# Keys of a quantised attention: two float32r parts and paired heads instead of three bf16 parts

## The chip, the cores and the metric

The kernel runs on the eight cores of one Trainium2 chip. Each core computes one of the eight batch rows, 256 tokens by 512 features, with its own copy of every weight; the cores exchange nothing. The metric is the device time of the slowest core in microseconds (us). A core has five engines that run beside each other and are ordered by semaphores alone: TensorE (PE, matrix products; its loads of the stationary operand are shown apart as PEld), VectorE (DVE), ScalarE (ACT), GpSimd (POOL) and the queue that issues DMA transfers (SP).

## The reference

The program is one decoder layer of three blocks, each followed by a layer norm: a cross attention with fake quantisation, a second attention with fp8 steps, and a block that joins a third attention with a feed-forward part. The change lies in the first block:

```python
def _fq_sym(x, axis):
    s = jnp.maximum(jnp.max(jnp.abs(x), axis=axis, keepdims=True) / 127.0, 1e-08)
    q = jnp.clip(jnp.round(x / s), -127.0, 127.0) * s
    return x + jax.lax.stop_gradient(q - x)
H, hd = (NUM_HEADS, HEAD_DIM)                      # 16 heads of 32
q = (x @ Wq + bq).reshape(1, B * N, H, hd)         # 256 queries on a core
kv = (cond @ Wkv + bkv).reshape(1, -1, 2, H, hd)   # 256 keys, shared by all cores
...
q = _fq_sym(q * scale, axis=-1); k = _fq_sym(k, axis=-1); v = _fq_sym(v, axis=2)
attn = jax.nn.softmax(jnp.einsum('bhqd,bhkd->bhqk', q, k).astype(jnp.float32), axis=-1)
attn = _fq_unsigned(attn, axis=-1)
out = jnp.einsum('bhqk,bhkd->bhqd', attn, v)
return out @ Wp + bp
```

The quantised queries are integers from -127 to 127 with one scale per token and head. The quantised keys are such integers times their scale, which differs from key to key, so the kernel multiplies it in before the scores. A key is then a float32 number that no single bf16 number holds.

## The kernel before

The function `first_attention` is one block of hand-ordered programs, one per engine; nothing reorders them. The order written in the code is the order on each engine, and a wait holds up everything that is behind it on its engine.

**Keys.** `keys()` on PE projects the 256 keys in two tiles of 128 rows (j = 0, 1) into two PSUM banks. DVE adds the bias, finds the range of each head, scales, rounds and clips both tiles (L724 to L748). Then the two tiles part. For j = 0, DVE multiplies the scale back in (L740) and cuts each key into three bf16 parts: `part_k(0, a)` casts (L757), `rest_k(0, a)` subtracts what was cast (L765), three casts and two subtractions, with the work on the first query tile in between. For j = 1, POOL does the multiplication and the subtractions (L412, L415) and ACT the casts (L628), in turns. The tile `k_part` holds, per row and head, 3 x 32 bf16 numbers.

**Transposes.** `transpose_k(j, i)` on PE (L478) waits for `parts_ready[j]` and turns 8 heads, each 96 columns wide, one transpose per head; four such groups make 32 transposes. ACT copies the groups of j = 0 out of PSUM (L633) and DVE those of j = 1 (L769). The queries are treated alike: `repeat_q(t)` on DVE writes the integers three times side by side in bf16 (L823, L825), `transpose_q(t, i)` turns 8 heads (L496), and ACT copies them (L637). PE does the third block of values, `values(2)`, between the keys' and the queries' transposes, and `values(3)` after the first two scores.

**The softmax loop.** There are 16 visits: two query tiles of 128, and in each 8 pairs of heads. `score(v)` on PE (L536) multiplies the two heads of a pair, 96 rows deep, the three key parts against three copies of the query, and signals `scored`:

```python
for i in range(2):
    h = 2 * g + i
    last = nc.tensor.matmul(s_ps[v % 2][:, i, :], qT[0:96, t, h, :], kT[0:96, h, :], start=True, stop=True)
last.then_inc(scored, 1)
```

DVE takes the maximum (L831) and scales it (L837), ACT exponentiates (L650), DVE rounds the probabilities to integers (L842), PE turns them (L546), ACT copies them (L658) and PE weighs the values (L560). Two score banks alternate, so `score(v)` waits for the exponentials of visit v - 2. Between the visits stand other things: on DVE the quantisation of the values (visits 1 to 4) and of the second query tile (5, 6), on PE the products that fold weights of the third block together (`fold_o` L507, `fold_v` L520), on POOL the split of the output weights (L423 to L427).

**The stage's end.** After the loop PE projects the output (L576), DVE adds the residual and normalises. SP loads the weights for the second stage (L167): two slots of 512 KB early, two more when POOL has split the output weights, and four when `vm_done` says that the last `fold_v` is through. ACT then splits these slots into high and low parts (L228). A barrier of all engines (L93) ends the block, and the next stage begins.

Of the kernel before, what the change touches and what calls it, by code (L numbers as in the profile page):

```python
# [10 lines left out]
ALU = mybir.AluOpType  # L11
# [242 lines left out]
def first_attention(nc, A, x1, W, folded, ident_f, xrow, q_f, affine):  # L254
# [4 lines left out]
    HG, QH = HEADS1 // 2, HEADS1 // 2  # L259
# [6 lines left out]
    with ExitStack() as ctx:  # L266
# [14 lines left out]
        k_f, k_part = m.sb("k_f", [P, 2, D]), m.sb("k_part", [P, 2, HEADS1, 3, HD1], BF16)  # L281
        k_am, k_s, k_r = (m.sb(n, [P, 2, HEADS1]) for n in ("k_am", "k_s", "k_r"))
        kT = m.sb("kT", [P, HEADS1, KEYS], BF16)
# [7 lines left out]
        q_rep = m.sb("q_rep", [P, TILES, HEADS1, 3, HD1], BF16)  # L291
        qT = m.sb("qT", [P, TILES, HEADS1, P], BF16)
# [23 lines left out]
        kT_ps = [[as_heads(o_ps), as_heads(y_ps)], [t[:, :, :].rearrange("p i k -> p (i k)").bitcast(BF16).rearrange(  # L316
            "p (h c) -> p h c", c=P) for t in s_ps]]
        y_ps, o_ps = [y_ps, q_ps[0]], [o_ps, q_ps[1]]
        qT_ps = [[as_heads(q_ps[t]), as_heads(y_ps[0])] for t in range(TILES)]
# [77 lines left out]
        def _(pool):  # L397
# [50 lines left out]
        def _(pe):  # L448
# [76 lines left out]
            def score(v):  # L525
                t, g = v // HG, v % HG
                if g % (HG // 2) == 0:
                    pe.wait_ge(qT_ready, 2 * t + 1 + g // (HG // 2))
                if v == 0:

                    for j in range(2):
                        pe.wait_ge(kT_copied[j], 2)
                wait(pe, exped, v - 1)
                for i in range(2):
                    h = 2 * g + i
                    last = nc.tensor.matmul(s_ps[v % 2][:, i, :], qT[0:96, t, h, :], kT[0:96, h, :], start=True, stop=True)  # L536
                last.then_inc(scored, 1)
# [87 lines left out]
        def _(act):  # L625
            def part_k(a):
                act.wait_ge(k_rest, a + 1)
                nc.scalar.copy(k_part[:, 1, :, a, :], k_f[:, 1, :].rearrange("p (h d) -> p h d", d=HD1)  # L628
                               ).then_inc(k_high if a < 2 else parts_ready[1], 1)
# [41 lines left out]
            for a in range(3):  # L671
                part_k(a)
# [43 lines left out]
        def _(dve):  # L716
# [1663 lines left out]
```

## Time and profile before

| | |
|---|---|
| median of 3 runs | 461.46 us (459.98 to 462.34) |
| profiled execution | 461.56 us |
| its span, slowest core (core 0) | 459.7 us, other cores 452.8 to 457.9 |
| mean granted clock of PE, core 0 | 0.895 of 2.4 GHz |
| PE busy | 373.2 us (81%) |
| DVE busy | 352.6 us (77%) |
| ACT busy | 278.3 us (61%) |
| POOL busy | 179.2 us (39%) |
| PE, scores of the first attention (L536) | 32 matmuls, 8.6 us |

All times inside the program are counted from the start of the span of core 0. The busy share is an average over three stages with different limits, so the rows below come from stretches of the first stage. The clock that PE is granted is 1.00 at 2.4 GHz and 0.50 at 1.2 GHz; a mean in between is a stretch with both.

### The profile page before, as it was taken

The page shows a single profiled execution, that of the slowest core. Times are in us where ns is not written, and L with a number is a line of the kernel's source. Part 1 is how long each engine was busy: PE and PEld are TensorE (multiplying, and loading weights), DVE is VectorE, ACT ScalarE, POOL GpSimd, SP SyncE. Part 2 cuts the span into 40 slices and gives each one's busy share as a digit, 9 for nine tenths or more (in the row PEclk, how much of TensorE's full clock was granted, in tenths as well). Part 3 has the DMA queues.
Part 4 walks back from the last instruction along what each step waited for, and adds up shares of the span by engine and source line. Part 5 has one row for each costly group of instructions (what it writes and reads, how often), then busy time and mean ns, then how long its engine had stood idle before and what let it go on. Part 6 is the DMA issues. An engine that isn't in the chain of part 4 may idle for free. (4 is left out here: it accounts for less than half of the span.)

```text
span 459.7 us, 6967 instructions; the slowest of 8 cores (452.8 to 459.7 us)
## 1 busy us (share of the span) xinstructions
PE 373.2 (81%) x2216; PEld 303.6 (66%) x2216; DVE 352.6 (77%) x830; ACT 278.3 (61%) x640; POOL 179.2 (39%) x205
## 2 busy tenths in 40 slices
PE   3858579923766988999999998979288899999993
PEld 1446368812646766777777675757187888999983
DVE  0696988778978999888779889989766677565762
ACT  1325669577574668676768777977423585665710
POOL 1450770228485325645355422532351000006761
PEclk9997655775777899999999999999879899999998
DMA  7940520135154334152241315325461022073001
GB/s 189 310 165 2 185 92 2 25 160 188 48 179 137 114 117 138 51 179 93 91 139 56 130 58 172 109 93 165 136 218 47 2 93 93 2 268 103 0 1 46
DMA packets 22099, 50.52 MB, mean 110 GB/s; under 512 B 3664, under 2 KB 5248, under 8 KB 22016
## 3 DMA queue, kind: packets, MB, share of 16 engines
q1 hardware_dynamic: 22064, 50.08, 33.4%
q8 instruction: 18, 0.29, 0.3%
q14 instruction: 17, 0.14, 0.1%
HBM read 49.50 MB, written 0.52 MB: 109 GB/s over the span
## 5 line engine op out<-in xcount | busy, mean ns | idle before, releaser
L250 POOL TENSOR_TENSOR sh_w_kv<-sh_raw,sh_w_kv 128x512 fp32r<-128x512 f32 (+1 forms) x48 | 64.4, 1357 | 25.0 <-ACT sh_w_kv L228 24.7
L1102 PE MATMUL at_pq_ps<-sh_w_q,at_xq 128*128 128x512 f32 x128 | 36.4, 432 | 10.7 <-DVE at_xq L1495 7.3
L1306 ACT ACTIVATE at_e<-at_s_ps,at_nmax 128x256 f32<-128x256 f32 x64 | 29.7, 486 | 17.9 <-DVE at_nmax L1552 17.9
L1102 PEld LDWEIGHTS at_pq_ps<-sh_w_q,at_xq 128*128 128x128 f32 x128 | 25.2, 206 | 16.4 <-DVE at_xq L1495 7.7
L1175 PE MATMUL at_s_ps<-at_k_f,at_q_f 128*128 128x256 f32 x128 | 30.9, 385 | 2.0 <-ACT at_e L1306 2.0
L1175 PEld LDWEIGHTS at_s_ps<-at_k_f,at_q_f 128*128 128x128 f32 x128 | 24.6, 194 | 11.8 <-issue 9.2
L1850 POOL TENSOR_TENSOR ff_att<-sh_xn,ff_att 128x512 fp32r<-128x512 f32 x4 | 5.4, 1372 | 68.0 <-ACT ff_att L2127 68.0
L1203 PE MATMUL at_o_ps<-at_pT,at_v_f 128*128 128x512 f32 x64 | 30.1, 593 | 0.0
L1124 PE MATMUL at_pkv_ps<-sh_w_kv,at_xq 128*128 128x256 f32 x128 | 19.9, 315 | 10.9 <-DVE at_kn L1543 10.2
L250 DVE TENSOR_TENSOR sh_w_q<-sh_raw,sh_w_q 128x512 fp32r<-128x512 f32 x24 | 26.3, 1116 | 2.7 <-ACT sh_w_q L228 2.7
L1124 PEld LDWEIGHTS at_pkv_ps<-sh_w_kv,at_xq 128*128 128x128 f32 x128 | 18.2, 218 | 14.2 <-DVE at_kn L1543 13.1
L228 ACT CAST sh_w_kv<-sh_raw 128x512 fp32r<-128x512 f32 x40 | 25.0, 633 | 0.0
L1531 DVE TENSOR_SCALAR at_qn<-at_pq_ps,at_q_mv,at_q_rs 128x128 f32<-128x128 f32 x64 | 21.6, 400 | 2.2 <-POOL at_q_rs L1419 2.2
L228 ACT ACTIVATE sh_w_q<-sh_raw,sh_w_scale 128x512 fp32r<-128x512 f32 x30 | 21.8, 731 | 2.3 <-DMA sh_raw<-in_w_self 2.3
L1415 POOL TENSOR_SCALAR at_q_ve<-at_q_mv 128x4 f32<-128x4 f32 x16 | 3.5, 219 | 47.3 <-DVE at_q_mv L1507 47.2
L1567 DVE TENSOR_SCALAR at_e<-at_e,at_rden 128x256 f32<-128x256 f32 x64 | 21.3, 396 | 0.6
L1192 PE MATMUL at_pT_ps<-sh_ident,at_e 128*128 128x128 f32 x128 | 16.9, 275 | 5.9 <-DVE at_e L1567 3.7
L249 DVE SCALAR_TENSOR_TENSOR sh_w_q<-sh_raw,sh_w_scale,sh_w_q 128x512 fp32r<-128x512 f32 x24 | 19.3, 802 | 2.5 <-PEq L93 2.5
L1192 PEld LDWEIGHTS at_pT_ps<-sh_ident,at_e 128*128 128x128 f32 x128 | 14.3, 141 | 10.2 <-DVE at_e L1567 6.3
L650 ACT ACTIVATE s_e_f<-s_s_ps,s_nmax,s_q_s 128x256 f32<-128x256 f32 x32 | 17.8, 565 | 5.1 <-DVE s_nmax L837 5.0
L1129 PE MATMUL at_pkv_ps<-sh_w_kv,at_c_hi 128*128 128x512 f32 x64 | 20.3, 398 | 0.6 <-DVE at_kn L1543 0.6
L1552 DVE TENSOR_REDUCE at_nmax<-at_s_ps 128x4 f32<-128x1024 f32 x16 | 19.5, 1218 | 1.5 <-PE at_s_ps L1175 1.5
(311 smaller groups left out, 1132.9 us busy)
## 6 DMA issues: line engine op xcount, KB each, us to landing
sh_raw<-in_w_self SPq DMA_DIRECT2D x16, 512.0 KB, 6.2
sh_raw<-in_w_cross SPq DMA_DIRECT2D x16, 512.0 KB, 3.3
sh_raw<-in_wproj SPq DMA_DIRECT2D x16, 512.0 KB, 3.6
sh_raw<-in_w_gu SPq DMA_DIRECT2D x16, 512.0 KB, 3.9
sh_raw<-in_w_down SPq DMA_DIRECT2D x8, 512.0 KB, 4.3
sh_raw<-in_wqk SPq DMA_DIRECT2D x4, 512.0 KB, 3.2
sh_raw<-in_wkv SPq DMA_DIRECT2D x4, 256.0 KB, 7.3
sh_raw<-in_wq SPq DMA_DIRECT2D x4, 256.0 KB, 7.5
```

What stands on the lines that cost most here:

```text
L228: last = nc.scalar.mul(hi, src, scale) if scale is not None else nc.scalar.copy(hi, src)
L250: if scale is not None else ops.tensor_tensor(lo, src, f32(hi), ALU.subtract))
L1102: last = nc.tensor.matmul(pq_ps[j][:, :], xq8[:, 3 * kind, k, j * P:(j + 1) * P], w[:, d % 2, k, :], start=(k == 0 and y == 0), stop=(k == ...
L1124: last = nc.tensor.matmul(pkv_ps[:, cut], xq8[:, 1 + i, k, tok], w[:, d % 2, k, cut], start=(k == 0 and y == 0), stop=(k == KB - 1 and y = ...
L1129: last = nc.tensor.matmul(pkv_ps[:, :], c[:, k, tok], w[:, d % 2, k, :], start=(k == 0 and y == 0), stop=(k == KB - 1 and y == 2))
L1175: last = nc.tensor.matmul(s_ps[:, i, :], q_f[:, d % 2, u, i * P:(i + 1) * P], k_f[:, d % 2, keys], start=True, stop=True)
L1192: last = nc.tensor.transpose(pT_ps[:, kt, i, :], e[u][:, i, kt * P:(kt + 1) * P], ident[:, :])
L1203: last = nc.tensor.matmul(o_ps[:, :, :].rearrange("p h t -> p (h t)"), v_f[:, d % NV, kt, cols], pT[:, kt, :, :].rearrange("p i c -> p (i ...
L1306: last = nc.scalar.activation(e[u][:, i, :], s_ps[:, i, :], ACT.Exp, bias=nmax[u][:, i:i + 1], accum_out=den[u][:, i:i + 1])
L1531: last = nc.vector.tensor_scalar(qn[d % 2][:, j, c], pq_ps[j][:, c], q_mv[:, j, h, 0:1], q_rs[:, j, h:h + 1], ALU.subtract, ALU.mult)
L1552: nc.vector.tensor_reduce(nmax[u][:, :], s_ps[:, :, :], axis=AX.X, op=ALU.max, negate=True).then_inc(max_ready, 1)
L1567: last = nc.vector.tensor_scalar(e[u][:, i, :], e[u][:, i, :], rden[u][:, i:i + 1], None, ALU.mult)
```

## The change

A key is now cut into two float32r parts instead of three bf16 parts: a high one (a cast to float32r) and the rest (one subtraction, which writes straight into the part). Two heads with two parts each fill 2 x 2 x 32 = 128 columns, so one transpose takes a pair of heads, and 16 transposes stand in place of 32. They run in float32 with the float32 identity. The queries are written twice in place of three times. In `score`, the two heads of a pair now stand in rows 0 to 63 and 64 to 127 of the operands, so that the two matmuls use different row tiles of the array, and the second waits until the first is through:

```diff
-        k_f, k_part = m.sb("k_f", [P, 2, D]), m.sb("k_part", [P, 2, HEADS1, 3, HD1], BF16)
+        k_f, k_part = m.sb("k_f", [P, 2, D]), m.sb("k_part", [P, 2, HEADS1, 2, HD1], F32R)
-        kT = m.sb("kT", [P, HEADS1, KEYS], BF16)
+        kT = m.sb("kT", [P, HG, KEYS], F32R)
-        q_rep = m.sb("q_rep", [P, TILES, HEADS1, 3, HD1], BF16)
-        qT = m.sb("qT", [P, TILES, HEADS1, P], BF16)
+        q_rep = m.sb("q_rep", [P, TILES, HEADS1, 2, HD1], F32R)
+        qT = m.sb("qT", [P, TILES, HG, P], F32R)
...
         @block.gpsimd
-            for a in range(2):
-                pool.wait_ge(k_high, a + 1)
-                nc.gpsimd.tensor_tensor(k1, k1, k_part[:, 1, :, a, :], ALU.subtract).then_inc(k_rest, 1)
+            pool.wait_ge(k_high, 1)
+            nc.gpsimd.tensor_tensor(k_part[:, 1, :, 1, :], k1, f32(k_part[:, 1, :, 0, :]), ALU.subtract).then_inc(parts_ready[1], 1)
...
             def transpose_k(j, i):
                 pe.wait_ge(parts_ready[j], 1)
-                for h in range(QH):
-                    last = nc.tensor.transpose(kT_ps[j][i][0:96, h, :],
-                                               k_part[:, j, i * QH + h, :, :].rearrange("p a d -> p (a d)"), ident[:, :])
+                for g in range(QG):
+                    pair = slice(2 * (i * QG + g), 2 * (i * QG + g) + 2)
+                    last = nc.tensor.transpose(kT_ps[j][i][:, g, :], f32(k_part[:, j, pair, :, :]).rearrange("p h a d -> p (h a d)"),
+                                               ident_f[:, :])
...
             def score(v):
                 for i in range(2):
-                    h = 2 * g + i
-                    last = nc.tensor.matmul(s_ps[v % 2][:, i, :], qT[0:96, t, h, :], kT[0:96, h, :], start=True, stop=True)
-                last.then_inc(scored, 1)
+                    r = slice(i * 2 * HD1, (i + 1) * 2 * HD1)
+                    nc.tensor.matmul(s_ps[v % 2][:, i, :], qT[r, t, g, :], kT[r, g, :], start=True, stop=True).then_inc(scored, 1)
+                    if i == 0:
+                        pe.wait_ge(scored, 2 * v + 1)
...
         @block.scalar
-            for a in range(3):
-                part_k(a)
+            high_k()
...
             def copy_q(t, i):
                 act.wait_ge(qT_done, 2 * t + i + 1)
-                nc.scalar.copy(qT[0:96, t, i * QH:(i + 1) * QH, :], qT_ps[t][i][0:96, :, :]).then_inc(qT_ready, 1)
+                nc.scalar.copy(qT[:, t, i * QG:(i + 1) * QG, :], qT_ps[t][i]).then_inc(qT_ready, 1)
...
         @block.vector
+            def high_k(j):
                 kl[j].settle()
-                kl[j](nc.vector.tensor_tensor(k_heads(j), k_heads(j), k_part[:, j, :, a, :], ALU.subtract))
+                kl[j](nc.vector.tensor_copy(k_part[:, j, :, 0, :], k_heads(j)))
+
+            def low_k(j):
+                kl[j].settle()
+                nc.vector.tensor_tensor(k_part[:, j, :, 1, :], k_heads(j), f32(k_part[:, j, :, 0, :]), ALU.subtract
+                                        ).then_inc(parts_ready[j], 1)
...
-                nc.vector.tensor_copy(q_rep[:, t, :, 1:3, :],
-                                      q_rep[:, t, :, 0:1, :].to_broadcast([P, HEADS1, 2, HD1])).then_inc(q_int, 1)
+                nc.vector.tensor_copy(q_rep[:, t, :, 1, :], f32(q_rep[:, t, :, 0, :])).then_inc(q_int, 1)
...
-            part_k(0, 0)
+            high_k(0)
             scale_q(0)
-            rest_k(0, 0)
+            low_k(0)
             round_q(0)
-            part_k(0, 1)
-            rest_k(0, 1)
-            part_k(0, 2)
             repeat_q(0)
```

On DVE, from the first key part (`s_k_part`) to the copies of the second key tile (`s_kT`), this stood in the kernel before; L757 casts a part, L765 subtracts it, L817 and L819 round the queries, L823 and L825 write them (`s_q_rep`):

```order
17 L765 TENSOR_TENSOR s_k_f<-s_k_f,s_k_part 128x512
18 L817 TENSOR_TENSOR sh_xn<-sh_xn,s_q_r 128x512
19 L819 TENSOR_SCALAR sh_xn<-sh_xn 128x512
20 L757 CAST s_k_part<-s_k_f 128x16x32
21 L765 TENSOR_TENSOR s_k_f<-s_k_f,s_k_part 128x512
22 L757 CAST s_k_part<-s_k_f 128x16x32
23 L823 TENSOR_SCALAR s_q_rep<-sh_xn 128x16x32
24 L825 COPY s_q_rep<-s_q_rep 128x16x64
25 L799 TENSOR_TENSOR sh_xn<-s_q_ps,s_bq 128x512
26 L803 TENSOR_REDUCE s_q_am<-sh_xn 128x16
27 L769 COPY s_kT<-s_s_ps 96x8x128 x2
```

And this stands there now (L761 is the one subtraction, L820 and L822 write the queries, L766 copies the keys):

```order
17 L761 TENSOR_TENSOR s_k_part<-s_k_f,s_k_part 128x16x32
18 L814 TENSOR_TENSOR sh_xn<-sh_xn,s_q_r 128x512
19 L816 TENSOR_SCALAR sh_xn<-sh_xn 128x512
20 L820 TENSOR_SCALAR s_q_rep<-sh_xn 128x16x32
21 L822 CAST s_q_rep<-s_q_rep 128x16x32
22 L796 TENSOR_TENSOR sh_xn<-s_q_ps,s_bq 128x512
23 L800 TENSOR_REDUCE s_q_am<-sh_xn 128x16
24 L766 CAST s_kT<-s_s_ps 128x4x128 x2
```

Three instructions are gone between the rounding of the queries and their writing, and the subtraction in row 17 is now the last that the key transposes of the first tile wait for; nothing else on DVE has another place.

On PE, from the first query transposes to the third score pair, with the semaphores that a row waits for, this stood before (`s1_qT_ready`: query copy done; `s1_exped`: exponentials done; L461 is a block of values):

```order
44 L496 MATMUL s_q_ps<-s_ident,s_q_rep 96x128 [waits s1_kT_copied0,s1_q_int]
45 L496 MATMUL s_q_ps<-s_ident,s_q_rep 96x128 x7
46 L536 MATMUL s_s_ps<-s_kT,s_qT 128x256 [waits s1_kT_copied1,s1_kT_copied0,s1_qT_ready]
47 L536 MATMUL s_s_ps<-s_kT,s_qT 128x256
48 L496 MATMUL s_y_ps<-s_ident,s_q_rep 96x128 [waits s1_kT_copied0,s1_q_int]
49 L496 MATMUL s_y_ps<-s_ident,s_q_rep 96x128 x7
50 L536 MATMUL s_s_ps<-s_kT,s_qT 128x256 x2
51 L461 MATMUL s_pT_ps<-s_cT,sh_raw 128x256 x4
52 L536 MATMUL s_s_ps<-s_kT,s_qT 128x256 [waits s1_exped]
53 L536 MATMUL s_s_ps<-s_kT,s_qT 128x256
```

And this stands there now:

```order
44 L498 MATMUL s_q_ps<-sh_ident,s_q_rep 128x128 [waits s1_kT_copied0,s1_q_int]
45 L498 MATMUL s_q_ps<-sh_ident,s_q_rep 128x128 x3
46 L538 MATMUL s_s_ps<-s_kT,s_qT 128x256 [waits s1_kT_copied1,s1_kT_copied0,s1_qT_ready]
47 L538 MATMUL s_s_ps<-s_kT,s_qT 128x256 [waits s1_scored]
48 L498 MATMUL s_y_ps<-sh_ident,s_q_rep 128x128 [waits s1_kT_copied0,s1_q_int]
49 L498 MATMUL s_y_ps<-sh_ident,s_q_rep 128x128 x3
50 L538 MATMUL s_s_ps<-s_kT,s_qT 128x256
51 L538 MATMUL s_s_ps<-s_kT,s_qT 128x256 [waits s1_scored]
52 L461 MATMUL s_pT_ps<-s_cT,sh_raw 128x256 x4
53 L538 MATMUL s_s_ps<-s_kT,s_qT 128x256 [waits s1_exped]
54 L538 MATMUL s_s_ps<-s_kT,s_qT 128x256 [waits s1_scored]
```

The order is the same; the transposes are half as many and 128 wide, and the second matmul of each score pair has a wait of its own (`s1_scored`) that it didn't have.

## Rows read from the trace of the kernel before

**Rows 1.** Time order, TensorE: start us, us, line, operation [idle before, releaser].

```profile
33.52 1.09 PE L478 MATMUL s_o_ps<-s_ident,s_k_part 128*96 128x128 bf16 x8 [5.39 <-DVE s_k_part L757]
...
36.96 3.02 PE L461 MATMUL s_pT_ps<-s_cT,sh_raw 128*128 128x256 f32 x8
39.81 0.61 PE L496 MATMUL s_q_ps<-s_ident,s_q_rep 128*96 128x128 bf16 x8
41.52 0.39 PE L536 MATMUL s_s_ps<-s_kT,s_qT 96*128 96x256 bf16 x2 [1.10 <-ACT s_qT L637]
...
42.42 1.89 PE L461 MATMUL s_pT_ps<-s_cT,sh_raw 128*128 128x256 f32 x8
```

**Rows 2.** Stretch, length, busy us of PE, PEld, DVE, ACT, POOL; clock, DMA, GB/s.

```profile
28.00:33.50 5.50, 0.13 (x1) 0.00 (x0) 5.40 (x8) 1.36 (x3) 3.66 (x3) 0.89 0.14 57
33.50:38.00 4.50, 4.48 (x35) 4.31 (x36) 3.46 (x7) 1.92 (x2) 0.00 (x0) 0.50 0.02 4
50.00:66.00 16.00, 10.74 (x78) 7.89 (x79) 14.16 (x26) 10.14 (x27) 14.82 (x14) 0.50 0.26 95
66.00:84.00 18.00, 18.00 (x129) 16.37 (x128) 15.21 (x42) 15.51 (x43) 1.39 (x6) 0.50 0.15 58
```

**Rows 3.** Time order, ScalarE, 25 to 90 us.

```profile
40.46 1.01 ACT L637 COPY s_qT<-s_q_ps 96x1024 bf16<-96x1024 bf16 x1 [3.90 <-PE s_q_ps L496]
...
79.53 0.58 ACT L664 CAST s_xT_hi<-s_y_ps 128x512 fp32r<-128x512 f32 x1
```

**Rows 4.** Time order, VectorE, 25 to 43 us.

```profile
27.12 1.15 DVE L812 TENSOR_SCALAR s_q_r<-s_q_r 128x16 f32<-128x16 f32 x1
28.19 0.68 DVE L765 TENSOR_TENSOR s_k_f<-s_k_f,s_k_part 128x512 f32<-128x512 f32 x1
...
31.86 0.41 DVE L757 CAST s_k_part<-s_k_f 128x512 bf16<-128x512 f32 x1
...
33.38 0.42 DVE L823 TENSOR_SCALAR s_q_rep<-sh_xn 128x512 bf16<-128x512 f32 x1
...
36.35 0.69 DVE L769 COPY s_kT<-s_s_ps 96x1024 bf16<-96x1024 bf16 x1 [0.77 <-PE s_s_ps L478]
37.20 0.69 DVE L769 COPY s_kT<-s_s_ps 96x1024 bf16<-96x1024 bf16 x1 [0.17 <-PE s_s_ps L478]
...
38.37 0.17 DVE L812 TENSOR_SCALAR s_q_r<-s_q_r 128x16 f32<-128x16 f32 x1
41.95 0.69 DVE L831 TENSOR_REDUCE s_mx<-s_s_ps 128x2 f32<-128x512 f32 x1 [3.41 <-PE s_s_ps L536]
```

**Rows 5.** Waits of SP's queue: who waited for whom, us, times, longest.

```profile
SPq L167 <- PE s_o_ps L520: 22.8, 1, 22.8
```

**Rows 6.** Time order, GpSimd, 25 to 43 us.

```profile
27.09 1.15 POOL L415 TENSOR_TENSOR s_k_f<-s_k_f,s_k_part 128x512 f32<-128x512 f32 x1 [0.73 <-ACT s_k_part L628]
28.20 3.46 POOL L418 TENSOR_TENSOR sh_x<-sh_x,s_bp 128x512 f32<-128x512 f32 x2
```

**Rows 7.** Time order, TensorE, 66 to 90 us.

```profile
67.58 0.59 PE L536 MATMUL s_s_ps<-s_kT,s_qT 96*128 96x256 bf16 x2
67.96 0.63 PE L546 MATMUL s_pT_ps<-s_ident_h,s_p_q 128*128 128x128 f16 x4
...
75.69 1.09 PE L568 MATMUL s_y_ps<-sh_ident,s_o_f 128*128 128x128 f32 x4
...
89.00 0.60 PE L568 MATMUL s_q_ps<-sh_ident,s_o_f 128*128 128x128 f32 x4
```

**Rows 8.** Time order, TensorE, last attention, 345 to 347 us.

```profile
345.47 0.40 PE L1927 MATMUL ff_s_ps<-ff_mask,ff_ident_b 128*128 128x128 bf16 x4
345.79 0.63 PE L1922 MATMUL ff_s_ps<-ff_att 32*128 32x256 f32 x12
346.36 0.40 PE L1927 MATMUL ff_s_ps<-ff_mask,ff_ident_b 128*128 128x128 bf16 x4
346.56 0.60 PE L1892 MATMUL ff_pT_ps<-ff_xT,sh_w_q 128*128 128x256 f32 x3
```

More of the change, by code:

```diff
@@ L258, in first_attention @@
     EPS = 1e-5
-    HG, QH = HEADS1 // 2, HEADS1 // 2
+    HG = HEADS1 // 2
+    QG = HG // 2
     STEPS = TILES * HG
@@ L315, in first_attention @@
         as_heads = lambda t: t[:, :].bitcast(BF16).rearrange("p (h c) -> p h c", c=P)
-        kT_ps = [[as_heads(o_ps), as_heads(y_ps)], [t[:, :, :].rearrange("p i k -> p (i k)").bitcast(BF16).rearrange(
-            "p (h c) -> p h c", c=P) for t in s_ps]]
+        as_pairs = lambda t: t[:, :].rearrange("p (g c) -> p g c", c=P)
+        kT_ps = [[as_pairs(o_ps), as_pairs(y_ps)], [as_pairs(t[:, :, :].rearrange("p i k -> p (i k)")) for t in s_ps]]
         y_ps, o_ps = [y_ps, q_ps[0]], [o_ps, q_ps[1]]
-        qT_ps = [[as_heads(q_ps[t]), as_heads(y_ps[0])] for t in range(TILES)]
+        qT_ps = [[as_pairs(q_ps[t]), as_pairs(y_ps[0])] for t in range(TILES)]
         vT_ps = as_heads(o_ps[0])
@@ L494, in transpose_q @@
                 wait(pe, qT_ready, 2 * t)
-                for h in range(QH):
-                    last = nc.tensor.transpose(qT_ps[t][i][0:96, h, :], q_rep[:, t, i * QH + h, :, :].rearrange("p a d -> p (a d)"),
-                                               ident[:, :])
+                for g in range(QG):
+                    pair = slice(2 * (i * QG + g), 2 * (i * QG + g) + 2)
+                    last = nc.tensor.transpose(qT_ps[t][i][:, g, :], f32(q_rep[:, t, pair, :, :]).rearrange("p h a d -> p (h a d)"),
+                                               ident_f[:, :])
                 last.then_inc(qT_done, 1)
@@ L625, in _, with high_k @@
         def _(act):
[L626 to L629, printed above, removed]
+            def high_k():
+                act.wait_ge(k_rest, 1)
+                nc.scalar.copy(k_part[:, 1, :, 0, :], k_f[:, 1, :].rearrange("p (h d) -> p h d", d=HD1)).then_inc(k_high, 1)
             def copy_k(i):
                 act.wait_ge(kT_done[0], i + 1)
-                nc.scalar.copy(kT[0:96, i * QH:(i + 1) * QH, 0:P], kT_ps[0][i][0:96, :, :]).then_inc(kT_copied[0], 1)
+                nc.scalar.copy(kT[:, i * QG:(i + 1) * QG, 0:P], kT_ps[0][i]).then_inc(kT_copied[0], 1)
             def copy_q(t, i):
                 act.wait_ge(qT_done, 2 * t + i + 1)
-                nc.scalar.copy(qT[0:96, t, i * QH:(i + 1) * QH, :], qT_ps[t][i][0:96, :, :]).then_inc(qT_ready, 1)
+                nc.scalar.copy(qT[:, t, i * QG:(i + 1) * QG, :], qT_ps[t][i]).then_inc(qT_ready, 1)
             def bias_v(f):
@@ L824, in repeat_q @@
                 ql.settle()
-                nc.vector.tensor_copy(q_rep[:, t, :, 1:3, :],
-                                      q_rep[:, t, :, 0:1, :].to_broadcast([P, HEADS1, 2, HD1])).then_inc(q_int, 1)
+                nc.vector.tensor_copy(q_rep[:, t, :, 1, :], f32(q_rep[:, t, :, 0, :])).then_inc(q_int, 1)
             def maximum(v):
                 t, h = v // HG, slice(2 * (v % HG), 2 * (v % HG) + 2)
-                dve.wait_ge(scored, v + 1)
+                dve.wait_ge(scored, 2 * v + 2)
                 nc.vector.tensor_reduce(mx[:, t, h], s_ps[v % 2][:, :, :], axis=AX.X, op=ALU.max, negate=True
```

9 lines of the change are left out of this document (1 added, 8 removed).

## The prediction

> **What bounds the kernel now.** I read the clock and the engines by stretch first, then the waits, then the time-ordered rows of each engine around the keys. Only the first stage is touched. In it the reader is to see four things.
>
> First, TensorE (PE) stands and waits for the keys that VectorE (DVE) prepares: 5.39 us idle before the first key transpose [rows 1], so from 33.52 - 5.39 = 28.13. The granted clock is 0.89 on average from 28 to 33.5, so it was full for most of this gap and fell to 1.2 GHz near its end; from 33.5 to 38 it is 0.50 [rows 2], and 8 key transposes take 1.09 us.
>
> Second, behind the transposes everything queues in PE's order: the third block of values (8 matmuls, 3.02 us, where the next block took 1.89), the transposes of the queries, ScalarE's (ACT) copy of them (1.01 us), and the first scores at 41.52 [rows 1, 3]. DVE waited 3.41 us for these and took the first maximum at 41.95 [rows 4].
>
> Third, from 50 to 66 us DVE is busy 14.16 of 16 us, and PE is not the bound: extra work on the values and the second query tile stands between the softmax steps. From 66 to 84 us PE is busy 18.00 of 18.00 us at a granted clock of 0.50, which is 1.2 GHz [rows 2]; there each PE instruction costs its full time.
>
> Fourth, the stage's end hangs on PE: SP holds back the weight loads for the second stage until PE's last folding matmul (L520), a wait of 22.8 us [rows 5]. ACT splits those loads, and the barrier follows. So a shift of PE's loop shifts the loads and the rest of the program; I carry it to the end one for one.
>
> **The change part by part.** DVE loses, per program, one cast, one subtraction and one cast between `round_q(0)` and `repeat_q(0)`. They stand from 31.86 to the start of the next kept operation at 33.38 [rows 4]: -1.52 us. The keys' parts become ready at the subtraction that stands at 28.19 and takes 0.68, so at 28.87; before it was just ahead of PE's start at 33.52.
>
> POOL loses one of its two subtractions (1.15 us at 27.09) and starts its two residual additions (3.46 us) earlier, near 26.4 [rows 6]. DVE is slow wherever they overlap: a scaling of 16 numbers per row took 1.15 us beside the removed subtraction (27.12 to 28.27) [rows 4, 6]. With less POOL work that can save DVE from nothing to 1.1 us, or put the delay ahead of the keys' subtraction instead of behind it: the parts are then ready between 28.9 and 29.9. I take 29.4, and 0.2 saved on DVE.
>
> PE's gap shrinks from 5.39 to about 1.3 us. As the clock held through the first three quarters of the long gap, I take it that it stays at 2.4 GHz over the short one. A float32 transpose group of 4 took 0.60 us at full clock, 1.09 at half [rows 7]: half the transposes at twice the time each, so the type is worth nothing by itself. Spacing at full clock is about 0.11 us, 16 of them 1.8 us: 29.4 to 31.2. Values 1.85: 33.1. Query transposes 0.5: 33.6. ACT's copy of 128x512 float32 by the nearest row 0.58 in place of 1.01 [rows 3]: done at 34.3.
>
> DVE becomes the later side. Its last operation before the key copies ended at 36.35 - 0.77 = 35.58 [rows 4]; less 1.52 and 0.2 it ends at 33.9. Two copies of 0.69 (the same as before: half as many elements, at four bytes; bounds 0.45 and 0.8 each) end at 35.2, and `scale_q(1)`, which before lay in the wait (37.89 to 38.54), now ends at 35.9. First scores at 35.2, out about 0.43 + 0.2 later (below), so the first maximum comes at 35.9 in place of 41.95: **-6.0 us** (bounds -5.5 and -7.2). Until 66 us DVE goes on as before, 6.0 us earlier; a score pair that is 0.2 to 0.5 us later has cover there, as PE is busy 10.74 of 16 us [rows 2]. `repeat_q(1)` and the casts to float32r I cost at nothing: one operation for one, and the second copy writes half the elements.
>
> The price is the order in the score pair. Before, the second matmul followed at its stream: at half clock a pair occupies PE from 67.58 to 67.96, 0.19 us each, and its last result is out at 0.59, so one matmul's result takes 0.40 [rows 7]. Now the second waits for that result: it starts about 0.45 (0.05 for the semaphore, as from ACT's end at 41.47 to PE's start at 41.52 [rows 1, 3]) in place of 0.19, which is +0.26 a pair. Behind this waiting matmul on PE stand the transposes of the probabilities, the weighing and the folds; DVE's maximum waits for it, and ACT's exponentials for that. At full clock, with a pair of 0.39 and a stream of half of 0.19, the same step gives +0.24, and 0.20 is the low bound.
>
> The pair also changes the rows of the array in use. The last attention does so already: four mask matmuls followed by full-height matmuls take 0.20 us to the next start (346.36 to 346.56), the same four followed by 32-row tiles 0.32 (345.47 to 345.79) [rows 8]. So a change of tiles costs 0.12 at full clock; two of them a visit are 0.24, at half clock perhaps 0.48. Bounds for a visit: +0.20 and +0.74; I take +0.40, nearer the measured half-clock step plus a part of the two changes. Seven score pairs (visits 9 to 15) lie in the packed stretch: 2.8 us. Visits 7 and 8, where DVE waits for PE, give 0.4 together, the shorter query copy (-0.43) being set against their two pairs. Sum **+3.2 us** (bounds +1.6 and +6.0).
>
> A rule speaks against the change here. The Trainium skill, "TensorEngine Tiling (Array Packing)", Key Properties, says that changing the tiling mode drains TensorE while changing the tile inside a mode does not. The mask rows agree with a cost of 0.12 us on that side [rows 8]. By the rule, with a full drain on both sides of every pair, the loop would give back 0.74 a visit, 6.0 us in all, and the sum would be 0; by the rows at full clock (0.24 + 0.24 = 0.48) it would be near my value.
>
> Sum: -6.0 + 3.2 = -2.8 us. The profiled execution took 461.56 us around its span of 459.7, against a median of 461.46; the difference is nothing, so 458.7 us.
>
> **The rivals.**
> A. The loop gives nothing back. If the earlier start leaves PE at 2.4 GHz into the loop, DVE and ACT bound the visits and the pair hides. For it: the window from 50 to 66 shows that PE has slack where DVE is loaded. Against: 66 to 84 us had no PE gap and still 0.50 [rows 2]. Time: -6.0 + 0.4, so 456.0.
> B. The clock falls anyway in the gap before the key transposes. Then 16 float32 transposes take as long as the 32 of half the size did, 3.4 us from 33.52 to 36.96, the values about 3.0, the query transposes 0.9, the copy 0.6, and the first maximum comes near 38.4: -3.5 + 3.2, so 461.3. For it: it did fall in this place [rows 2]. Against: the gap is a quarter of the old one.
> C. Slower: the ordered wait. A pair that costs PE 1.0 us more (drain, semaphore, an unhidden float32r weight load and drain again, all at 1.2 GHz) is dear on nine visits (9.0 us), while the gain stays at 6.0: 464.6. It decides from 6.0 / 9 = 0.67 us a visit; more than 0.92 shows as slower. For it: PE's full stretch has no slack at all. Against: 0.12 per tile change in the rows.
> D. The gain stops at the stage's end, because the second stage's loads or the slowest core are set by something that doesn't move: 461.5. Against: the loads are issued on PE's word.
>
> **How the numbers follow.** Forecast 0.50 (457.0 to 460.3 as its own range), A 0.15, B 0.11, C 0.12, D 0.12. What a measurement of this kernel can tell from no change is about 0.5%, 2.3 us: faster is below 459.15. The forecast gives 0.36 of its 0.50 to faster and the rest to same; A is all faster; B gives 0.02 to faster and 0.09 to same; D is same; C splits into 0.08 slower and 0.04 same. Faster 0.53, same 0.39, slower 0.08; I move 0.02 from same to slower for unforeseen contention. The range leaves out the better half of A, and of C all but its mild cases: 455.6 to 462.0.
>
> **What would show it.** Right: PE's idle before the first key transpose near 1 to 2 us; 16 float32 transposes in about 2 us; first maximum near 36 on this core; the pitch of visits 9 to 12 up by 0.2 to 0.7 us; the release of the weight loads 2 to 4 us earlier. Wrong: a clock of 0.5 from 29 to 34 us (B), a full clock between 60 and 80 (A), pairs over 1.1 us long (C), the loads earlier but the second stage not (D).

## The result and the profile after

The changed kernel took 468.93 us in the median of 5 runs (467.66 to 481.83), the kernel before 462.34 us beside it (5 runs, 459.98 to 463.23). The ratio is 1.0145, with a 95% interval of 1.0111 to 1.0179: **slower by 1.45%**. The one run at 481.83 was disturbed and the ratio leaves it out. The forecast was 458.7 us with a range that ended at 462.0, so the time lies outside it, and the sign is the other one.

The profiled execution took 468.51 us. The cores' spans run from 457.9 to 466.7 us, 463.4 in the mean, where before they had 456.1 in the mean and 459.7 at most. Cores 0 and 5 share the longest span. The page is of core 5; the time-ordered rows below are of core 0, as the rows of before are. Span, two lines of the busy table, and the group of the first attention's scores:

```profile
span 466.7 us, 6897 instructions; the slowest of 8 cores (457.9 to 466.7 us)
...
PE 384.1 (82%) x2184; PEld 308.1 (66%) x2184; DVE 351.2 (75%) x827; ACT 275.5 (59%) x638; POOL 178.0 (38%) x204
...
L538 PE MATMUL s_s_ps<-s_kT,s_qT 64*128 64x256 f32 x32 | 17.5, 548 | 4.1 <-DVE s_kT L766 1.9
```

PE is busy 10.9 us more than before, and 8.9 of them stand in one line: the 32 score matmuls take 17.5 us in place of 8.6.

**The start came as forecast.** Time-ordered rows of TensorE, core 0 (start, length, line, operation, idle before and its releaser):

```profile
28.54 0.66 PE L479 MATMUL s_o_ps<-sh_ident,s_k_part 128*128 128x128 f32 x4
29.03 0.60 PE L479 MATMUL s_y_ps<-sh_ident,s_k_part 128*128 128x128 f32 x4
29.47 1.04 PE L479 MATMUL s_s_ps<-sh_ident,s_k_part 128*128 128x128 f32 x8
30.34 1.89 PE L461 MATMUL s_pT_ps<-s_cT,sh_raw 128*128 128x256 f32 x8
...
35.05 0.79 PE L538 MATMUL s_s_ps<-s_kT,s_qT 64*128 64x256 f32 x2 [1.95 <-DVE s_kT L766]
35.77 0.82 PE L498 MATMUL s_y_ps<-sh_ident,s_q_rep 128*128 128x128 f32 x4
36.52 1.21 PE L538 MATMUL s_s_ps<-s_kT,s_qT 64*128 64x256 f32 x2
37.66 3.78 PE L461 MATMUL s_pT_ps<-s_cT,sh_raw 128*128 128x256 f32 x8
```

and of VectorE, the same core:

```profile
27.80 0.69 DVE L761 TENSOR_TENSOR s_k_part<-s_k_f,s_k_part 128x512 fp32r<-128x512 f32 x1
...
30.54 1.38 DVE L820 TENSOR_SCALAR s_q_rep<-sh_xn 128x512 fp32r<-128x512 f32 x1
...
33.62 1.28 DVE L766 CAST s_kT<-s_s_ps 128x512 fp32r<-128x512 f32 x2
...
35.87 0.69 DVE L827 TENSOR_REDUCE s_mx<-s_s_ps 128x2 f32<-128x512 f32 x1 [0.32 <-PE s_s_ps L538]
...
42.35 1.22 DVE L770 TENSOR_REDUCE s_v_am<-s_v_f 128x4 f32<-128x1024 f32 x1 [3.08 <-ACT s_v_f L643]
```

The first maximum stands at 35.87 where it was at 41.95 [rows 4]: 6.08 us earlier. The 16 transposes take 1.80 us (28.54 to 30.34), and PE doesn't wait for the keys at all any more. But it now stands idle 1.95 us before the first scores, and what follows is new: the second pair takes 1.21 us, the fourth block of values 3.78 where it took 1.89 [rows 1], and DVE waits 3.08 us for ACT's bias of those values. The stretches of core 0 (busy us of PE, PEld, DVE, ACT, POOL; granted clock; DMA) show why:

```profile
28.00:33.50 5.50, 4.89 (x31) 3.75 (x29) 5.36 (x7) 2.17 (x5) 3.25 (x2) 1.00 0.26 104
33.50:38.00 4.50, 2.84 (x9) 1.70 (x10) 4.01 (x18) 1.59 (x5) 0.00 (x0) 0.79 0.01 4
50.00:66.00 16.00, 14.50 (x82) 11.04 (x83) 12.67 (x27) 10.72 (x29) 13.46 (x17) 0.50 0.26 93
66.00:84.00 18.00, 17.37 (x91) 13.16 (x91) 11.29 (x29) 11.44 (x32) 0.00 (x0) 0.50 0.07 28
84.00:88.00 4.00, 4.00 (x20) 3.33 (x20) 2.78 (x8) 1.97 (x7) 0.00 (x0) 0.50 0.00 0
88.00:92.00 4.00, 4.00 (x38) 3.82 (x37) 1.23 (x5) 1.37 (x2) 2.18 (x4) 0.66 0.01 4
```

The clock is full to 33.5 (before 0.89, then 0.50 from 33.5 on [rows 2]), falls inside the stretch from 33.5 to 38 (a mean of 0.79 over 4.5 us puts the fall near 36.1, about 1 us behind the end of the gap), and is 1.2 GHz in the stretches from 50 to 88. From 66 to 84 us PE did 129 matmuls before [rows 2] and does 91 now, at the same clock and nearly as busy (17.37 against 18.00).

**Where the time went.** The maxima of DVE, one a visit, are a clean measure of the loop. The mean over the eight cores, from the time-ordered rows of each (us; "projected" is the end of the last output projection on PE, L576 before):

| | before | after | difference | forecast |
|---|---|---|---|---|
| first maximum (visit 0) at | 40.63 | 34.96 | -5.67 | -6.0 |
| visit 0 to 8 | 23.71 | 26.55 | +2.84 | +0.4 |
| visit 8 to 15 | 15.32 | 21.19 | +5.87 | +2.8 |
| visit 15 to projected | 12.11 | 14.36 | +2.25 | 0 |
| projected to the second stage's first scores | 9.41 | 9.78 | +0.37 | 0 |
| from there to the end of the span | 354.90 | 356.55 | +1.65 | 0 |
| span | 456.08 | 463.39 | +7.3 | -2.8 |

Of the +2.84, 2.23 is one pitch (the time from one maximum to the next), from visit 1 to 2, 4.49 in place of 2.26, where DVE waits for the values. The granted clock is not all of it: on cores 6 and 7 the block of values ran in 1.99 us, at full clock, and the pitch is still 3.08, because the block starts 1.23 us behind the first maximum where before it started 0.47 behind; on the other six cores the pitch is 4.17 to 5.72. At the stage's end, SP's wait for the last folding matmul, which releases the weight loads, is 29.3 us on core 0 where it was 22.8 [rows 5]; it begins earlier and ends later:

```profile
SPq L167 <- PE s_o_ps L522: 29.3, 1, 29.3
```

That PE instruction ends at 92.14 on core 0 in place of 88.41: 3.7 us later where the forecast had it 2 to 4 earlier.

### The profile page after: what moved, and what is told of

It is laid out like the page before. It is cut to its first block and busy times, and to the rows that moved or that the text cites. A ratio compares the mean times of both kernels' runs of the same rounds, so it can differ in the third digit from the quotient of the medians.

```text
span 466.7 us, 6897 instructions; the slowest of 8 cores (457.9 to 466.7 us)
## 1 busy us (share of the span) xinstructions
PE 384.1 (82%) x2184; PEld 308.1 (66%) x2184; DVE 351.2 (75%) x827; ACT 275.5 (59%) x638; POOL 178.0 (38%) x204
## 5 line engine op out<-in xcount | busy, mean ns | idle before, releaser
L1095 PE MATMUL at_pq_ps<-sh_w_q,at_xq 128*128 128x512 f32 x128 | 35.1, 419 | 10.7 <-DVE at_xq L1488 7.3
L1095 PEld LDWEIGHTS at_pq_ps<-sh_w_q,at_xq 128*128 128x128 f32 x128 | 24.2, 198 | 16.2 <-DVE at_xq L1488 7.7
L1212 PE MATMUL at_pq_ps<-sh_w_q,at_xq 128*128 128x512 f32 x64 | 21.5, 419 | 0.0
L538 PE MATMUL s_s_ps<-s_kT,s_qT 64*128 64x256 f32 x32 | 17.5, 548 | 4.1 <-DVE s_kT L766 1.9
```

The costliest lines, as they stand in the source:

```text
L1095: last = nc.tensor.matmul(pq_ps[j][:, :], xq8[:, 3 * kind, k, j * P:(j + 1) * P], w[:, d % 2, k, :], start=(k == 0 and y == 0), stop=(k == ...
L1212: last = nc.tensor.matmul(pq_ps[j][:, :], cat_q[:, s % RING, h * SEQ + j * P:h * SEQ + (j + 1) * P], w[:, par, k, :], start=(s == 0 and h ...
```

## The experiments

Two groups of four kernels, each beside runs of the kernel before on its chip: 461.91 us (24 runs) for the first group, 462.01 (15 runs) for the second. The measure is the same for all: the maxima, mean of eight cores.

| | visit 0 at | 0 to 8 | 8 to 15 | 15 to projected | median | ratio to before |
|---|---|---|---|---|---|---|
| before | 40.63 | 23.71 | 15.32 | 12.11 | | |
| after | 34.96 | 26.55 | 21.19 | 14.36 | 468.93 | 1.0145 (1.0111 to 1.0179) |
| wait_alone | 40.93 | 24.14 | 16.86 | 13.80 | 465.32 | 1.0075 (1.004 to 1.011) |
| full_rows | 34.62 | 24.64 | 16.40 | 12.75 | 459.54 | 0.994 (0.9915 to 0.9966) |
| full_rows_wait | 35.22 | 25.29 | 19.62 | 14.99 | 465.2 | 1.0072 (1.0046 to 1.0098) |
| values_early | 35.15 | 24.31 | 21.17 | 14.57 | 465.99 | 1.0085 (1.0049 to 1.0121) |
| full_rows_values | 34.55 | 24.00 | 16.09 | 10.91 | 457.4 | 0.9901 (0.9879 to 0.9922) |
| before_values | 41.52 | 23.71 | 15.23 | 11.21 | 462.01 | 0.9995 (0.9973 to 1.0017) |
| full_rows_wait_cover | 34.95 | 25.73 | 18.15 | 14.43 | 463.62 | 1.0037 (1.0024 to 1.0051) |
| tiles_cover | 34.80 | 28.02 | 21.41 | 14.44 | 469.3 | 1.0151 (1.012 to 1.0182) |

**wait_alone: the kernel before, with nothing but the order in the pair.**

```diff
-last = nc.tensor.matmul(s_ps[v % 2][:, i, :], qT[0:96, t, h, :], kT[0:96, h, :], start=True, stop=True)
+nc.tensor.matmul(s_ps[v % 2][:, i, :], qT[0:96, t, h, :], kT[0:96, h, :], start=True, stop=True).then_inc(scored, 1)
+if i == 0:
+    pe.wait_ge(scored, 2 * v + 1)
```

> The kernel before (three bf16 parts, 96 rows, one transpose per head) with one edit: the second matmul of each score pair waits until the first is through. Theory (the wait is the price: it exposes the first matmul's whole latency and the second's weight load): a pair that held PE 0.38 us at half clock holds it about 0.9 to 1.0; nine pairs where PE is the bound, 0.55 x 9 = 5 us slower, near 467. Rival 1 (the change of row tiles is the price): only the latency step of 0.26 as forecast, 2.3 us slower, near 464.5. Rival 2 (float32r weights are the price): under 464.

A pair on core 0, TensorE, and then its weight loads (PEld):

```profile
63.89 0.39 PE L536 MATMUL s_s_ps<-s_kT,s_qT 96*128 96x256 bf16 x1
...
68.75 0.83 PE L536 MATMUL s_s_ps<-s_kT,s_qT 96*128 96x256 bf16 x2
69.37 0.63 PE L547 MATMUL s_pT_ps<-s_ident_h,s_p_q 128*128 128x128 f16 x4
```

```profile
68.54 0.29 PEld L536 LDWEIGHTS s_s_ps<-s_kT,s_qT 96*128 96x128 bf16 x1
69.19 0.10 PEld L536 LDWEIGHTS s_s_ps<-s_kT,s_qT 96*128 96x128 bf16 x1 [0.35 <-PE s_s_ps L536]
```

The first result takes 0.39, the second load starts 0.44 after the first matmul, and the next work 0.18 behind it: 0.62 a pair, against 0.38 before [rows 7]. That is the forecast's own latency step (0.26) for bf16, and the maxima say the same: 1.54 over seven visits, 0.22 each. So the theory's pair of 0.9 to 1.0 missed, and rival 1 had the pair right. But the time is 3.4 us up, and 1.69 of it comes after the loop. The granted clock tells where; the first two rows are the kernel before, the others this one, both core 0:

```profile
84.00:88.00 4.00, 4.00 (x36) 3.48 (x36) 1.53 (x4) 1.37 (x2) 2.19 (x4) 0.64 0.00 0
88.00:92.00 4.00, 3.65 (x20) 2.75 (x20) 3.92 (x8) 2.31 (x5) 1.18 (x2) 1.00 0.29 72
```

```profile
84.00:88.00 4.00, 4.00 (x27) 3.38 (x27) 2.04 (x5) 1.27 (x3) 2.19 (x4) 0.50 0.00 0
88.00:92.00 4.00, 4.00 (x21) 3.60 (x21) 2.23 (x5) 0.15 (x1) 0.98 (x2) 0.50 0.17 31
```

On this core the clock was back at 2.4 GHz within the last foldings before; here it isn't by 92 us, and the same foldings and projections run on at 1.2 GHz. In the stretch from 84 to 88 six of the eight cores are lower than before (0.50 to 0.67 where they had 0.64 to 1.00); cores 5 and 7 are at 1.00. Cores 0 and 1 of this profile are granted 0.81 in the stretches where the other six are granted 1.00; on the other six the part behind the loop is 1.78 longer than on the same cores before, so these two do not make the difference. In the mean of this profile the order in the pair costs about as much behind the loop as in it.

**full_rows: the changed kernel without the row tiles and without the order.** Two heads still share a transpose and an array height of 128 rows, but each head's queries are padded with 64 zero rows over the other head's keys, so both matmuls run on all rows.

```diff
-qT = m.sb("qT", [P, TILES, HG, P], F32R)
+qT = m.sb("qT", [P, HEADS1, P], F32R)          # zeroed once by POOL; two 64-row copies per group
-nc.tensor.matmul(s_ps[v % 2][:, i, :], qT[r, t, g, :], kT[r, g, :], start=True, stop=True).then_inc(scored, 1)
-if i == 0:
-    pe.wait_ge(scored, 2 * v + 1)
+last = nc.tensor.matmul(s_ps[v % 2][:, i, :], qT[:, 2 * g + i, :], kT[:, g, :], start=True, stop=True)
```

> The changed kernel without row tiles and without the wait: the transposed query of each head is copied into all 128 rows with zeros in the other head's 64 rows, so both heads multiply the same 128 rows of the keys, one after the other as before. Keys in two float32r parts, paired transposes and all else as in the changed kernel. Theory (wait and tiles together cost 0.77 us a pair): the pair goes back to about 0.4 us at half clock, visits 9 to 15 to the pitch of before, and what remains of the earlier start comes out: 456 to 460. Rival (float32r operands are slow to load): the pair still holds PE 0.7 us or more, 463 to 466.

459.54, inside the theory's range, and 0.6% faster than before: the early start is worth something when the pair is not ordered. Core 0, TensorE (the second row is the second matmul of the pair by itself) and the weight loads:

```profile
60.37 0.77 PE L538 MATMUL s_s_ps<-s_kT,s_qT 128*128 128x256 f32 x2
60.73 0.41 PE L538 MATMUL s_s_ps<-s_kT,s_qT 128*128 128x256 f32 x1
60.95 0.65 PE L548 MATMUL s_pT_ps<-s_ident_h,s_p_q 128*128 128x128 f16 x4
```

```profile
60.30 0.55 PEld L538 LDWEIGHTS s_s_ps<-s_kT,s_qT 128*128 128x128 f32 x2
```

and the weight loads of a pair in the kernel before, whose first matmul starts at 67.58 and whose next work at 67.96 [rows 7]:

```profile
67.37 0.32 PEld L536 LDWEIGHTS s_s_ps<-s_kT,s_qT 96*128 96x128 bf16 x2
```

A pair takes 0.58, between the theory's 0.4 and the rival's 0.7, and the theory missed there: +0.20 where nothing waits, and +0.15 a visit over visits 8 to 15. The second matmul starts 0.36 behind the first, where a bf16 matmul took 0.19 on average, and the next work 0.22 behind the second. The float32r loads last until 60.85, beyond the start of the second matmul; the bf16 loads were through at 67.69, before the second matmul started (67.75). That points to the load; it was not tested apart from the matmul's type. The float32r operands alone are not free.

**full_rows_wait: the same with the order in the pair.** It is full_rows with `then_inc(scored, 1)` on both matmuls and the wait between them.

> As the run with full rows and zeros, but the second matmul of a pair waits for the first, so that only the wait is added to it and against the changed kernel only the row tiles are gone. Theory (the wait): the pair holds PE 1.0 us or more at half clock, 466 to 469, like the changed kernel. Rival (the row tiles): the pair holds PE 0.65 to 0.75, 460 to 463.

465.2 lies between theory and rival, and the pair is the theory's, so both the order and the tiles cost. Core 0:

```profile
63.79 0.58 PE L538 MATMUL s_s_ps<-s_kT,s_qT 128*128 128x256 f32 x1
...
65.63 1.20 PE L538 MATMUL s_s_ps<-s_kT,s_qT 128*128 128x256 f32 x2
66.63 0.65 PE L549 MATMUL s_pT_ps<-s_ident_h,s_p_q 128*128 128x128 f16 x4
```

```profile
65.56 0.33 PEld L538 LDWEIGHTS s_s_ps<-s_kT,s_qT 128*128 128x128 f32 x1
66.25 0.29 PEld L538 LDWEIGHTS s_s_ps<-s_kT,s_qT 128*128 128x128 f32 x1 [0.35 <-PE s_s_ps L538]
```

Here is the term that the forecast lacks. A float32r result takes 0.58 where bf16's took 0.39, so the second load starts 0.62 after the first matmul (bf16: 0.44); and that load, 0.29 long where bf16's is 0.10, can't begin before the wait ends, so the next work starts 0.38 behind it (bf16: 0.18). 1.00 a pair: the order costs 0.42 with float32r and 0.24 with bf16. Per visit it is (19.62 - 16.40) / 7 = 0.46. In some kernels part of the cores are back at 2.4 GHz before visit 15; on those that stay at a granted clock of 0.50 from visit 8 to 15 the steps come out alike: 0.16 for float32r without the order, 0.44 for its order (0.23 in bf16).

The changed kernel adds the tiles to that. Its pair on core 0:

```profile
65.52 1.21 PE L538 MATMUL s_s_ps<-s_kT,s_qT 64*128 64x256 f32 x2
66.66 0.61 PE L549 MATMUL s_pT_ps<-s_ident_h,s_p_q 128*128 128x128 f16 x4
```

```profile
65.51 0.28 PEld L538 LDWEIGHTS s_s_ps<-s_kT,s_qT 64*128 64x128 f32 x1
66.15 0.28 PEld L538 LDWEIGHTS s_s_ps<-s_kT,s_qT 64*128 64x128 f32 x1 [0.35 <-PE s_s_ps L538]
66.66 0.35 PEld L549 LDWEIGHTS s_pT_ps<-s_ident_h,s_p_q 128*128 128x128 f16 x4 [0.22 <-issue]
```

1.14 a pair. The loads that follow a change of height start with their matmul, not ahead of it (65.51 beside 65.52; 0.07 ahead in full_rows_wait, 0.21 in wait_alone). Over visits 8 to 15 the tiles cost (21.19 - 19.62) / 7 = 0.22 a visit, two changes of 0.11, near the 0.12 that [rows 8] show for 32-row tiles. On core 0 both sides of the pair show it: the first score matmul starts 0.31 behind the matmul ahead of it where it is 0.21 in full_rows_wait, and the next work 0.51 behind the second where it is 0.38.

**values_early: the changed kernel, with the fourth block of values ahead of the first scores.** This fills PE's new gap of 1.95 us.

```diff
 transpose_q(0, 0)
+values(3)
 score(0)
 ...
 score(1)
-values(3)
```

> The changed kernel with the fourth block of values moved ahead of the first scores, into PE's wait of about 2 us for the key copies. Theory (3.2 us of the earlier start were given back because this block ran late and at half clock, so that DVE stood 3.4 us for it): DVE's wait for the value bias goes, the second query tile's transposes start about 3 us earlier, and so does the end of the loop: 465 to 466.5. Rival (the loop is bound elsewhere and eats the lead anyhow): 468 to 469.5.

465.99, inside the theory's range, 2.9 us under the changed kernel, though from another group of runs. Core 0:

```profile
31.44 1.89 PE L461 MATMUL s_pT_ps<-s_cT,sh_raw 128*128 128x256 f32 x8
33.55 0.79 PE L538 MATMUL s_s_ps<-s_kT,s_qT 64*128 64x256 f32 x2 [0.22 <-DVE s_kT L766]
...
36.71 1.21 PE L538 MATMUL s_s_ps<-s_kT,s_qT 64*128 64x256 f32 x2 [1.02 <-ACT s_e_f L652]
```

```profile
36.00:38.00 2.00, 1.23 (x4) 0.72 (x5) 1.90 (x8) 1.91 (x8) 0.00 (x0) 0.59 0.97 327
```

The block runs at full clock, PE waits 0.22 us, and visits 0 to 8 take 24.31: 2.24 us less, all of it in the pitch from 1 to 2 (2.26, as before). The loop behind is untouched (21.17). So the lead that was lost at the fourth block of values was lost because the block stood behind that gap. The move does not hold the clock up: it falls here too, near 36.4 on this core and before 41 on all eight, though from 22 us up to the fall no idle time of PE is longer than 1.03 us. The block now merely lies in front of it. What makes the clock fall is therefore not shown; the gap of 1.95 us alone is not it, as cores 6 and 7 of the changed kernel had it too and kept full clock until 44 and 40 us. Nor is the order in the pair the only cause of the late block: in full_rows, without it, the block took 3.02 to 3.33 us on four cores and 1.89 on the others.

**full_rows_values: full_rows with that same move.**

> The version with full rows and zeros (no row tiles, no wait) and, with it, the fourth block of values ahead of the first scores. Theory (two separate losses: the pair, and the lead given back at the values): both gains add up. The second tile's query transposes start 5.5 to 6 us earlier than in the kernel before, the loop is 1.0 us longer (float32r weight loads), so 4 to 5 us faster: 456 to 458.5. Rival (the lead is eaten elsewhere): no better than full rows alone, 459 to 460.

457.4 us, inside the theory's range, ratio 0.9901 (0.9879 to 0.9922): 1% faster than before, 2.4% under the changed kernel. The loop gives back 0.77 (16.09 against 15.32), and the clock is back at 2.4 GHz before the loop ends. Core 0:

```profile
72.00:78.00 6.00, 5.32 (x61) 4.64 (x60) 5.15 (x14) 5.63 (x16) 0.02 (x1) 1.00 0.01 3
78.00:82.00 4.00, 3.83 (x26) 3.00 (x25) 3.87 (x10) 1.84 (x5) 3.38 (x6) 1.00 0.51 172
```

Visit 15 to the projections' end takes 10.91 in place of 12.11, and the lead at that point is 6.2 us, of which 4.6 arrive in the time.

**before_values: the move alone, in the kernel before.**

> The kernel before with the fourth block of values moved ahead of the first scores, nothing else; a control for that move. Theory (the move pays only where TensorE waits about 2 us ahead of the first scores and the clock falls after it; here it waits 1.1 us and the block ran at full clock): first scores 0.5 to 1 us later, the value bias 0.5 earlier, end within 1 us of the kernel before, 461 to 463. Rival (the move pays by itself): 459 or less.

462.01, ratio 0.9995: the move pays nothing by itself. In the kernel before, the block already took 1.89 us behind a gap of 1.10 [rows 1], so there was nothing to save. (The tail is 0.9 shorter and the first maximum 0.9 later.)

**full_rows_wait_cover and tiles_cover: four probability transposes between the two matmuls of a pair,** to cover the wait; the first in full_rows_wait, the second in the changed kernel.

```diff
 if i == 0:
+    if between is not None:
+        transpose_p(between)          # visit v - 2
     pe.wait_ge(scored, 2 * v + 1)
```

> Full rows and zeros with the wait inside the pair kept, but with the four transposes of the probabilities of visit v-2 put between the two matmuls of a pair, so that TensorE has work while it waits. Theory (the wait costs by what it leaves uncovered: the first result's latency and the second weight load): from the second tile's query transposes to the last scores 22.1 us falls to 19 to 20, near the version without the wait; 460.5 to 463. Rival (the semaphore or the wait itself costs TensorE): 22 us stay, 464 to 466.

> The changed kernel (row tiles and wait) with the same four transposes between the two matmuls of a pair. Each pair then changes between 64-row tiles and full rows four times in place of two. Theory (a change of tiles costs about 0.12 us at half clock, uncovered latency and weight load about 0.4 to 0.6 a pair): 23.95 us from the second tile's query transposes to the last scores falls to 21 to 22.5; 464 to 467. Rival (the change of tiles is the larger price): 24 us or more, 468 to 471.

The first came out at 463.62, between the theory's 463 and the rival's 464; the second missed it on the side of the rival, 469.3. A pair of each, core 0, the first kernel first:

```profile
65.19 0.56 PE L538 MATMUL s_s_ps<-s_kT,s_qT 128*128 128x256 f32 x1
65.55 0.65 PE L551 MATMUL s_pT_ps<-s_ident_h,s_p_q 128*128 128x128 f16 x4
65.96 0.56 PE L538 MATMUL s_s_ps<-s_kT,s_qT 128*128 128x256 f32 x1
```

```profile
65.72 0.58 PE L538 MATMUL s_s_ps<-s_kT,s_qT 64*128 64x256 f32 x1
66.23 0.61 PE L551 MATMUL s_pT_ps<-s_ident_h,s_p_q 128*128 128x128 f16 x4
66.77 0.58 PE L538 MATMUL s_s_ps<-s_kT,s_qT 64*128 64x256 f32 x1
```

With full rows the cover hides about half of the wait: 0.21 a visit off 0.46 (18.15 against 19.62). In visits 0 to 8 it loses 0.44, which I did not take apart. With tiles the same cover doubles the changes of height, and a matmul's slot goes from 0.36 to 0.51. Between the two kernels lie (21.41 - 18.15) / 7 = 0.47 a visit, for four changes: 0.12 each, a second measurement of that price.

Two things were not tried: two row tiles in the same PSUM bank without the order, and one bank for each tile. So what row tiles cost or save without the order is open.

## Why the prediction was wrong

**The start: right in its sum, by errors that cancel.** -6.08 us on core 0, -5.67 in the mean, against -6.0. The short gap before the key transposes did not come at all: the keys' parts were ready at 28.49 (27.80 + 0.69), 0.9 earlier than taken, and PE went on without a wait. POOL's residual additions did not start at 26.4 but at 28.39, behind a DMA. The small scaling on DVE took 0.17, not 1.15, and the multiplication behind it 0.69 where before it took 1.75: 2.0 us less, of which the forecast had 0.2. Against that, the writing of the query (L820) lay beside the additions and took 1.38 where the row of before had 0.42 [rows 4], and DVE had begun the first cast 0.5 later. In all DVE came to the key copies 1.9 us earlier, near the 1.7 taken; that is luck. Transposes (1.80), values (1.89) and the two copies (1.28 for both) came as worked out.

**"Until 66 us DVE goes on as before, 6.0 us earlier": wrong, 2.2 us in one pitch.** This step failed. The forecast's own numbers had PE done with the query transposes at 33.6 and the first scores at 35.2, so a gap of 1.6 us was in the sum; but the clock was asked only of the gap before the key transposes. It held there and fell later, on most cores behind the gap before the first scores, so that the fourth block of values ran wholly or in part at 1.2 GHz on six of them, and DVE's quantisation waits for that block. Nor did the new pairs have the cover that the forecast gave them: on the two cores where the block ran at full clock, the pitch is still 0.8 longer. values_early shows that the loss goes when the block stands ahead of the first scores. Why the clock falls there is open, as it falls in values_early as well.

**The pair: the mechanism right, the size wrong by two.** Forecast +0.40 a visit (bounds 0.20 and 0.74); measured 5.87 / 7 = 0.84. (The bounds of the loop's sum, +1.6 and +6.0, do not follow from its terms: nine visits of 0.20 and 0.74, less 0.43, give 1.4 and 6.2.) The 0.84 comes apart as follows, per visit:

| | taken | measured | by |
|---|---|---|---|
| float32r operands, no order | 0 | 0.15 | full_rows against before |
| order in the pair | 0.26 | 0.46 (0.22 in bf16) | full_rows_wait against full_rows; wait_alone |
| two changes of height | 0.14 | 0.22 | after against full_rows_wait |
| sum | 0.40 | 0.84 | |

The latency was read from a bf16 row (0.40) and used for float32r, which takes 0.58; and the weight load, 0.10 behind a wait in bf16 and 0.28 in float32r, stood nowhere in the sum, only in rival C. The changes were priced rightly by [rows 8] and then counted at half. The upper bound, 0.74, fell short for the same reason: its 0.26 came from bf16 rows, and nothing in it was for the float32r operands.

The Trainium skill, "TensorE: Matmul & The Clock Gate", section Single matmul latency, states (219 + N) / 1.2 ns at the lower clock for a bf16 matmul, for N = 256 an estimate of 0.40 us. The bf16 row agrees with 0.39; the float32r rows are at 0.58. The Trainium skill, "TensorEngine Tiling (Array Packing)", Key Properties, says that changing the tiling mode drains TensorE. The runs agree that a change costs on both sides of the pair, 0.11 to 0.12 us each at 1.2 GHz; the 0.48 that the prediction allowed for two changes at that clock measured 0.22.

**"I carry it to the end one for one": wrong, 2.25 us up to the projections.** It was taken that the clock behind the loop stays as it was. Counted from the maximum of visit 15, the granted clock rises from 0.50 after 8.3 us in the changed kernel and after 2.0 before (means of the eight cores; on core 0 alone 6.1 and 5.9, so this core does not show it). The ten kernels part cleanly: in the six with the order in the pair the rise comes 6.3 to 9.8 us behind visit 15 and the projections are done after 13.80 to 14.99 us; in the four without it the rise lies between 2.3 us ahead and 3.8 behind, and the projections are done after 10.91 to 12.75. wait_alone has nothing else changed (+1.69). These are one profile each, and before_values moved the same part by -0.90 without touching the loop, so the size is less sure than the direction. Which property of the ordered pair holds the clock down was not tested.

**The rest: 0.37 to the second stage and 1.65 behind it, open.** On core 0 the four late weight loads took a median of 8.3 us to land where they took 6.3 before. The part behind the second stage's first scores has the same code in all ten kernels and took 354.9 to 356.7 us in their profiles, so the 1.65 need not belong to the change. Nothing was run to settle it.

**The rivals.** C was the nearest: PE's full stretch had no slack, and 0.84 is past the 0.67 from which it decided. But it is under the 0.92 from which C made the kernel clearly slower; on C's nine visits it gives 7.6 us against the gain of 6.0. C had 0.12 and 464.6, and it too kept the gain of 6.0 whole; the lost lead and the later clock made the rest. A fell with the clock of 0.50 from 66 to 84. B's gap kept its clock; what B said would follow, a block of values at 1.2 GHz, came one block later. D's form (the loads earlier, the second stage not) did not come up, as the loads were later. Of the signs, "pairs over 1.1 us long (C)" was seen at 1.14, and the one of the forecast, a pitch up by 0.2 to 0.7, gave 0.84.

## What to carry to other kernels

A wait between two matmuls cost here a result's latency plus a weight load that could no longer run ahead, and both must be read from a row of the operand type that will run there: 0.24 us a pair in bf16 was 0.42 in float32r. When a stage's start is shortened, list every gap that TensorE then has, not only the one that shrinks, and see which work stands behind it; work that is ready anyway belongs into the gap. Do not expect the clock to stay up because a gap is filled: here it fell all the same. Where a shared array height saves transposes, zero rows in the stationary operand kept the saving here without tiles or order: 0.6% faster than before instead of 1.45% slower, and 1% with the block of values moved.

## What the runs showed of the hardware

- At 1.2 GHz a float32r matmul of 256 columns gave its result after 0.56 to 0.58 us, bf16 after 0.39. Behind a wait the float32r weight load took 0.28 to 0.29, bf16's 0.10.
- A change between full height and 64-row tiles cost 0.11 to 0.12 us at 1.2 GHz, by two pairs of kernels with two and four changes a visit; the weight load behind it starts with its matmul and not ahead of it.
- Behind the gap before the first scores (1.95 us on seven cores, 1.41 on one) the block of values took 3.1 to 3.8 us on six cores, the one with 1.41 among them, and 1.99 on two; in full_rows it was long on four. Put into the gap, it took 1.89 to 2.28 on all eight. The clock fell in values_early as well, before 41 us on all eight cores, with no idle time of PE over 1.03 us between 22 us and the fall.
- In six kernels with an order in the score pair the granted clock rose again 6.3 to 9.8 us behind the last maximum of the loop, in four without it between 2.3 us ahead and 3.8 behind (means of eight cores, one profile each).
